# Expert results added to the output's rows by an indirect transfer, and X stored during the recurrence

## The edit

In the second pass each row of the experts' results is multiplied by half its gate on VectorE, in EO, and the indirect transfer adds it to the token's row of the output itself. The gate travels with the row in one more column (131 columns become 132). Rows whose number is no token's (4096 or more) fall outside the bound and are skipped. X is stored to the output piece by piece in the recurrence, each pair of tiles when the attention's output has been added to it; the first adding transfer waits for all of these stores. The reads of `token_rows`, the additions to X and the stores at the end go, and so do the gates by token of the second pass (`token_gates(1)`). The window of an expert starts at least one slot later, and its last slot is left out of the fourth transfer, which so has 127 rows in place of 128.

```diff
...
     x_v = x_d.rearrange("b (t p) d -> p (b t) d", p=P)
-    out_v = out.rearrange("b (t p) d -> p (b t) d", p=P)
-    DI = D + 3
+    out_v = out.rearrange("b (t p) d -> p b t d", p=P)
+    out_rows = out.rearrange("b l d -> (b l) d")
+    DI = D + 4
     SL = CAP // P
...
         brb, rev, eoffw = part(E), part(E), part(E)
-        rmask, trash, lane = part(TQ * E), part(NT), part(NT)
+        rmask, trash = part(TQ * E), part(NT)
         numbers = part(NT).bitcast(mybir.dt.int32)
...
         sidx = part(NT).bitcast(U32)
-        own = part(NT * E).rearrange("p (t e) -> p t e", e=E)
-        c0, taken = part(E), part(NT)
+        c0 = part(E)
         woff = part(E).bitcast(mybir.dt.int32)
...
                                  slots_d[k][ds(first, CAP), :].rearrange("(p s) d -> p (s d)", s=SL)).then_inc(s["rows_in"][e % 4], 16)
+
+                def store_tokens(o):
+
+                    sp.wait_ge(sem("attn_added"), o + 5)
+                    sp.dma_start(out_v[:, :, o, :], X[:, :, :].rearrange("p (b t) d -> p b t d", b=B)[:, :, o, 0:D]).then_inc(sem("tokens_stored"), 16)
                 if k:
...
                         load_ffn(1)
+                    for o in range(NO):
+                        store_tokens(o)
                     sp.wait_ge(sem("first_kept"), 2 * NO)
...
                     sp.wait_ge(sem("windows_ready"), 1)
-                    windows = [sp.value_load(woff[0:1, e:e + 1], min_val=2 * CAP * e, max_val=2 * CAP * e + CAP) for e in range(E)]
+                    windows = [sp.value_load(woff[0:1, e:e + 1], min_val=2 * CAP * e + 1, max_val=2 * CAP * e + CAP) for e in range(E)]
                 sp.wait_ge(s["scattered"], 16 * NT)
...
                     sp.wait_ge(s["returned"][r], 16 * SL * (k + 1) * (E // 4))
-                for grp in (turns if k == 0 else range(NG)):
+                if k:
+                    return
+                for grp in turns:
                     g4 = slice(grp * TG, grp * TG + TG)
...
             ffn_io(1)
-            with sp.Fori(0, NG) as g:
-                sp.wait_ge(sem("added1"), g * TG + TG)
-                sp.dma_start(out_v[:, ds(g * TG, TG), :], X[:, ds(g * TG, TG), 0:D]).then_inc(sem("out_in"), 16)
-            sp.wait_ge(sem("out_in"), 16 * NG)
+            sp.wait_ge(sem("tokens_stored"), 16 * NO)
...
                     one(g.memset(inc[1], 0.0))
-                    one(g.memset(lane, 1.0))
-                    one(g.memset(lane.rearrange("p (q l j) -> p q l j", l=B, j=TQ // B)[:, :, 0, :], 0.0))
                     one(g.iota(numbers.rearrange("p (q l j) -> p q l j", l=B, j=TQ // B), pattern=[[4 * P, NQ], [NO * P, B], [P, TQ // B]],
...
             one(g.iota(X[:, :, DI - 1:DI].bitcast(mybir.dt.int32), pattern=[[P, NT], [0, 1]], base=0, channel_multiplier=1))
+            one(g.memset(X[:, :, D + 2:D + 3], 0.0))
             make_consts()
...
                     pool.wait_ge(sem("back_zeroed"), 16 * E)
+                else:
+                    pool.wait_ge(sem("tokens_stored"), 16 * NO)
                 for e in range(E):
...
                     for c in range(SL):
+                        if k:
+                            rows = slice(0, P if c < SL - 1 else P - 1)
+                            g.indirect_dma_start(out_rows, bass.IndirectOffsetOnAxis(ap=XE[e % 4][rows, c, DI - 1:DI].bitcast(U32), axis=0),
+                                                 EO[e % 4][rows, c, :], None, bounds_check=N - 1, oob_is_err=False,
+                                                 compute_op=ALU.add).then_inc(s["returned"][e % 4], 16)
+                            continue
                         g.indirect_dma_start(back_d, bass.IndirectOffsetOnAxis(ap=XE[e % 4][:, c, DI - 1:DI].bitcast(U32), axis=0),
...
                                            op0=ALU.mult, op1=ALU.mult))
+                if k:
+                    did(v.tensor_scalar(column(k, Q, D + 2), lanes(gate[:, q], k), 0.5, None, ALU.mult))
                 dve_steps.wait()
...
-            def token_gates(k):
-
-                if k:
-                    did(v.tensor_tensor(own, rev.unsqueeze(1).to_broadcast([P, NT, E]), mrev.unsqueeze(2).to_broadcast([P, NT, E]), ALU.is_equal))
-                    dve_steps.wait()
-                    did(v.tensor_tensor(own, own, c0.unsqueeze(1).to_broadcast([P, NT, E]), ALU.mult))
-                    dve_steps.wait()
-                    did(v.tensor_reduce(taken, own, AX_X, ALU.add))
-                    dve_steps.wait()
-                    did(v.tensor_tensor(taken, taken, lane, ALU.mult))
-                    dve_steps.wait()
-                    did(v.tensor_tensor(slot, slot, taken, ALU.add))
-                    dve_steps.wait()
+            def token_gates():
+
                 did(v.tensor_scalar(keep, slot, CAP - 0.5, None, ALU.is_lt))
...
                     send(0, Q)
-                token_gates(0)
+                token_gates()
                 scale_weights()
...
                         dve.wait_ge(s["returned"][e % 4], 16 * SL * (k * E // 4 + e // 4))
-                    v.tensor_tensor(EO[e % 4], ps[4 + e % 2][:, :].rearrange("p (s d) -> p s d", s=SL),
-                                    fc[k].B2[:, e:e + 1, :].to_broadcast([P, SL, D]), ALU.add).then_inc(s["eout_ready"], 1)
+                    summed = v.tensor_tensor(EO[e % 4], ps[4 + e % 2][:, :].rearrange("p (s d) -> p s d", s=SL),
+                                             fc[k].B2[:, e:e + 1, :].to_broadcast([P, SL, D]), ALU.add)
+                    if k:
+                        did(summed)
+                        dve_steps.wait()
+                        v.tensor_tensor(EO[e % 4], EO[e % 4], XE[e % 4][:, :, D + 2:D + 3].to_broadcast([P, SL, D]),
+                                        ALU.mult).then_inc(s["eout_ready"], 1)
+                    else:
+                        summed.then_inc(s["eout_ready"], 1)
                     if e + 2 < E:
...
                 if k:
-                    for n in range(NG):
-                        gathered(n, n)
                     return
...
-                did(v.tensor_scalar(c0, ps[1][:, TQ * E:TQ * E + E * B].rearrange("p (e l) -> p e l", l=B)[:, :, 0], float(CAP), None, ALU.min))
+                did(v.tensor_scalar(c0, ps[1][:, TQ * E:TQ * E + E * B].rearrange("p (e l) -> p e l", l=B)[:, :, 0], float(CAP - 1), None, ALU.min))
                 dve_steps.wait()
                 v.tensor_tensor(woff, eoffw, c0, ALU.subtract).then_inc(sem("windows_ready"), 1)
-                token_gates(1)
```

## The computation

```python
def ffn(inputs, Wr, br, W1, b1, W2, b2):
    x = inputs.reshape(B * T, D)          # 4096 x 128
    C = N // E                            # 512
    probs = softmax(x @ Wr + br)
    gate, idx = max(probs), argmax(probs)
    mask = one_hot(idx, E)
    pos = (cumsum(mask, axis=0) * mask).astype(int32)
    mask = mask * (pos < C)
    gate = gate * sum(mask)
    combine = (gate * sum(mask) * one_hot(idx, E))[..., None] * one_hot(pos, C)
    expert_in = einsum('nd,nec->ecd', x, combine)
    h = relu(einsum('ecd,edf->ecf', expert_in, W1) + b1[:, None, :])
    eo = einsum('ecf,efd->ecd', h, W2) + b2[:, None, :]
    return einsum('ecd,nec->nd', eo, combine).reshape(B, T, D)

x = x + 0.5 * ffn(layernorm(x), ...)
x = x + attention(layernorm(x), ...)
x = x + 0.5 * ffn(layernorm(x), ...)
```

## Baseline

| | before |
|---|---|
| median of three runs | 571.73 us |
| profiled execution, its own time | 574.72 us |
| profiled execution, span | 573.0 us |
| PE busy | 353.5 us (62%) |
| DVE (VectorE) busy | 298.3 us (52%) |
| ACT (ScalarE) busy | 178.7 us (31%) |
| POOL (GpSimd) busy | 182.6 us (32%) |
| granted TensorE clock, mean | 0.823 |
| indirect transfers to the experts' slots (line 484), both passes | x64, 62.4 us, 975 ns each |
| indirect transfers to the tokens' rows (line 491), both passes | x64, 61.8 us, 966 ns each |

### Profiler output for the unedited kernel

How to read it: one execution, slowest core, us unless ns; L and a number is a source line. 1 busy time by engine, 2 the same in 40 slices (tenths; PEclk the granted TensorE clock), 3 DMA queues, 4 the chain that set the end, 5 groups by cost and what they waited for, 6 DMA issues and landing times. The chain is left out here.

```text
span 573.0 us, 19212 instructions
## 1 busy us (share of the span) xinstructions
PE 353.5 (62%) x8123; PEld 246.3 (43%) x8123; DVE 298.3 (52%) x1026; ACT 178.7 (31%) x310; POOL 182.6 (32%) x224
## 2 busy tenths in 40 slices
PE   5722166308959864985697764779998982045600
PEld 5711134204444443435344664368886772023400
DVE  7870133158638636552734491125788888323305
ACT  4522032104953232232224200234556444012200
POOL 5377257710121232122111404100000526707760
PEclk9999997757979967986797665689999996559865
DMA  8968324150040041005001403000000101123319
GB/s 249 292 219 224 98 60 117 56 156 1 0 104 17 2 110 50 1 2 137 25 0 32 128 1 95 22 4 2 0 1 1 39 30 41 52 89 97 94 50 289
DMA packets 44793, 42.74 MB, mean 75 GB/s; under 512 B 8973, under 2 KB 34081, under 8 KB 44737
## 3 DMA queue, kind: packets, MB, share of 16 engines
q1 hardware_dynamic: 40640, 33.46, 21.3%
q0 software_dynamic: 4096, 8.50, 4.5%
HBM read 22.48 MB, written 19.45 MB: 73 GB/s over the span
## 5 line engine op out<-in xcount | busy, mean ns | idle before, releaser
L484 POOL DMA_INDIRECT expert_rows<-X,KQ x64 | 62.4, 975 | 127.9 <-DVE KQ L1280 101.1
L680 PE MATMUL bank<-XNT,cw 128*128 (+1 forms) x192 | 88.7, 619 | 10.0 <-issue 9.3
L491 POOL DMA_INDIRECT token_rows<-W x64 | 61.8, 966 | 45.6 <-DVE W L1348 26.7
L680 PEld LDWEIGHTS bank<-XNT,cw 128*128 128x128 f32 x192 | 37.6, 199 | 56.9 <-issue 55.8
L640 PE MATMUL bank<-ident,W 128*128 128x128 f32 x64 | 13.4, 346 | 64.5 <-DVE W L1337 64.5
L1337 DVE TENSOR_SCALAR W<-W 128x128 f32<-128x128 f32 x64 | 18.1, 359 | 49.0 <-DMA W<-expert_rows 49.0
L640 PEld LDWEIGHTS bank<-ident,W 128*128 128x128 f32 x64 | 9.0, 173 | 78.1 <-issue 44.5
L702 PE MATMUL bank<-KQ 32*32 32x64 f32 x1024 | 28.5, 295 | 18.4 <-DVE VKA L1451 16.4
L702 PEld LDWEIGHTS bank<-KQ 32*32 32x32 f32 x1024 | 26.2, 159 | 20.8 <-issue 20.7
L812 PE MATMUL bank<-W 32*32 32x64 f32 x1024 | 27.9, 218 | 7.7 <-ACT W L1054 5.3
L1357 DVE SCALAR_TENSOR_TENSOR X<-XG,var,X 128x128 f32<-128x128 f32 x64 | 17.7, 347 | 27.4 <-DMA XG<-token_rows 27.4
(11 more groups left out here) (213 smaller groups left out, 784.8 us busy)
## 6 DMA issues: line engine op xcount, KB each, us to landing
expert_rows<-XG SPq DMA_DIRECT2D x21, 262.0 KB, 5.2
W<-expert_rows SPq DMA_DIRECT2D x16, 262.0 KB, 3.0
XG<-token_rows SPq DMA_DIRECT2D x16, 256.0 KB, 4.8
W<-gate_rows SPq DMA_DIRECT2D x32, 128.0 KB, 3.1
MX<-gate_rows SPq DMA_DIRECT2D x64, 64.0 KB, 2.2
X<-in_L_attn_hidden_states SPq DMA_DIRECT2D x4, 512.0 KB, 6.5
token_rows<-W SPq DMA_DIRECT2D x8, 256.0 KB, 4.8
out_x<-X SPq DMA_DIRECT2D x8, 256.0 KB, 3.3
```

Of the source, the lines that this page charges most:

```text
L484: g.indirect_dma_start(slots_d[k], bass.IndirectOffsetOnAxis(ap=sidx[:, Q * TQ + n:Q * TQ + n + 1], axis=0), X[:, t1, :], None).then_inc(s ...
L491: g.indirect_dma_start(back_d, bass.IndirectOffsetOnAxis(ap=XE[e % 4][:, c, DI - 1:DI].bitcast(U32), axis=0), EO[e % 4][:, c, :], None).th ...
L680: last = mm(ps[n % 4][:, :], cw[:, kind * KT + j, :], XNT[:, b, ds(s * 512 + j, 512)], start=j == 0, stop=j == KT - 1)
```

## Forecast, written ahead of the run

GpSimd, issuing 32 indirect transfers one after another, was taken to bound the last stretch. From 573.0, -15.9 + 0.7 + 0.7 = -14.5 us gave 557.2; allowing 3 us for adding transfers made 560.5 us, range 555.5 to 585.

## Measured

The edit cost 6.5% of the run time.

The changed kernel takes 611.42 us, the median of four runs (608.06 to 617.25), and the kernel before 572.41 us in the runs beside it. The ratio is 1.0654, with a 95% interval of 1.0592 to 1.0715: slower by 6.5%. One of the four runs, that of 617.25 us, fell in a slower state of the chip, and the ratio counts the other three. The profiled execution took 611.07 us, with a span of 609.3 us (573.0 before) and a mean granted clock of 0.794.

The account below looks back on a forecast made before the run.

Parts of the forecast that it names:

- GpSimd's time for a transfer: In the last stretch, GpSimd issues 32 indirect transfers one after another, 0.96 us of work every 1.26 us.
- the adding transfer, for which no row has a price: At the experts' results: it must also read the old row, with bounds checked; 3 us allowed in all.
- a later landing: Adding transfers land 1 to 2 us later, using up a 1.5 us slack, so a buffer's reload and the end come later.
- the strongest rival: GpSimd or DMA engines need 0.9 us more per adding transfer, 32 times: 29 us, giving 586; slower by over 1%: chance 0.25.
- the removed end: Reads, VectorE additions and SyncE stores after the last landing, from 557.1 to 573.0, go: 15.9 us saved.
- closing the program: At the kernel's end, an estimated 0.7 us of the 15.9 us stays.
- The stores in the recurrence: Stores of X move ahead of the scatter, where SyncE has little to do; priced at nothing.
- The multiplication by the gate: A second VectorE pass of about 0.7 us per expert; only the first expert's is on the path.

## Afterwards

### Why the prediction was wrong

**The main cause.** The changed kernel is slower because its indirect transfers, which GpSimd works off one after another at the end, became 2.5 times as dear: the mean went from 0.96 to 2.37 us, and the 32 of them from 40.27 to 85.28 us, 45.0 more. This is shown by two runs. With 128 rows in every transfer in place of 127 in each fourth, the kernel took 583.84 us in place of 611.42, so 27.6 us of the loss come from one missing row. With the addition taken away as well, it took 568.61 us, so the addition brings another 15.2. The two terms are 8 x 3.1 = 25 us and 32 x 0.6 = 19 us by the durations on GpSimd.

**The step that failed.** The prediction took GpSimd's time for a transfer over from the plain ones, 0.96 us every 1.26 us. For "the adding transfer, for which no row has a price", it allowed 3 us in all and thought of a later landing. The term was mis-sized, and it went by the wrong path: it is 45.0 us, and GpSimd's own time per transfer is what grew. Some 19 us of it are the addition's and some 25 are those of the row left out of each fourth transfer, which the prediction put at nothing without a word. The landing of a 128-row transfer did grow, from 2.3 us with plain writes to 3.2, and that cost no wait in the changed kernel, where the idle time before every transfer but the first is 0.30 us. A slower GpSimd also gives the others more time between experts.

**What the strongest rival had right.** The prediction named a dearer transfer on GpSimd as the way to a slower kernel, and worked out that 0.45 us more per transfer would eat the gain and 0.9 us would give 586 us. With the addition alone it was 0.6 us more, and that kernel took 583.84 us, 2% over the kernel before. By the prediction's sum 0.6 us more would give about 576; the rest is that the removed end was worth less (below). Its chance of 0.25 was too small for a cost that no row bounded while it counted 32 times.

**What was not seen at all.** The diff makes each fourth transfer one row shorter, and the prediction passed over it. That row was the greater part of the loss. 127 and 16 have no common divisor but 1; the trace counts 2048 packets for such a transfer where one of 128 rows has 144, GpSimd takes 4.70 us in place of 1.56, and the last one lands 11.0 us after its issue in place of 3.2. The row about the DMA engines and the packets from 598 us to the end of the changed kernel, when, but for the last packets of the transfer ahead of it (the first digit), only this transfer is under way:

```profile
DMA  6000000000000000123444434421110010000000
...
DMA packets 2115, 0.08 MB, mean 7 GB/s; under 512 B 1996, under 2 KB 2115, under 8 KB 2115
```

The share reaches four tenths of 16 engines, more than one engine could give, so the pieces are spread over many. The Trainium skill ("DMA: Bandwidth & Descriptors", section "Why a DMA increments its semaphore by 16 and not by 1") says that the number of engines is the largest up to 16 that divides the slowest dimension of both sides, and that 127 partitions get one; it names an exception for some direct copies only. This trace differs for an indirect transfer from GpSimd: many engines work, and it is the pieces that multiply. The measurement decides. With 124 rows in the fourth transfer there are 512 packets and 2.20 us.

**Why the addition costs GpSimd time.** The runs show that it does: 0.98 us plain and 1.56 adding, with the bound making no difference. A missing row costs 3.14 us more in an adding transfer and 1.58 in a plain one. If both are cut into the same pieces, a piece costs twice as much with the addition. That they are is not shown: a plain transfer of 127 rows makes 272 packets and an adding one 2048. The Trainium skill ("Collectives: The Full Stack", section "The bandwidth ceiling: the fold count and why AG ≠ RS ≠ AR") says of the reduce step of a collective that it needs two read descriptors for each chunk, one for each operand. The ratio of the two prices, 3.14 to 1.58, would fit that, but no view shows descriptors. And it can't be the whole cause: 0.8 ns more for each of 128 pieces is 0.1 us (an estimate from 3.14 and 1.58 us over 1904 further pieces), and the addition costs 0.58. The packets differ as well, 32 in a plain transfer of 128 rows and 144 in an adding one. Where the other 0.5 us go stays open.

**The removed end was worth less than predicted.** The prediction counted 15.9 us for the reads, additions and stores behind the last landing, less 0.7 for closing the program: 15.2. From the end of the last transfer on GpSimd to the end of the span the traces give 10.1 us less in the changed kernel, and 9.1 less with plain writes of 128 rows (17.23 less 8.17). In the changed kernel the late landing of the last transfer fills the place: GpSimd is through with it at 602.13, it lands at 608.4, and the span ends at 609.3. With plain writes of 128 rows it is GpSimd's drain, the instruction at its end that waits for its own work. In the kernel before, the drain ended at 563.7, 8.0 us after GpSimd's last transfer, and lay hidden behind the stores; with those plain writes it ends at 568.9, and the span at 569.2, though the last landing is at 562.3. So with the drain as it was, even free additions could have given no more here than 573.0 - 563.7 = 9.3 us, less the 0.3 or so that follow the drain. With plain writes of 128 rows the transfers themselves took 3.6 us longer than before (43.89 against 40.27), and the first began 1.6 us later, which leaves the 3.8 us between the spans, 573.0 and 569.2. By the timed runs the kernel with plain writes is 1.1% faster than the one before.

**What held.** The stores in the recurrence are free: TensorE's and VectorE's busy time between 400 and 475 us is the same to 0.1 us, and the first load of an expert's rows goes out at 503.75 where it was 503.83. The multiplication by the gate takes VectorE 0.69 us for each expert, as predicted (0.7), and only the first expert's lies on the path. The first transfer starts 1.35 us later; about half of that is this pass.

### What to carry to other kernels

An indirect transfer from GpSimd is priced by what GpSimd does for it, and an engine that works off 32 of them in a row multiplies each tenth of a microsecond by 32. So a form of the instruction that no row shows, an addition here, gets a wide range and not a small allowance. Its number of rows is best kept a multiple of 16, and a row more or less in the diff is a change to be priced like any other. Before the work behind an engine's last instruction is counted as a gain, look for that engine's drain: what was hidden behind that work is what the new end will wait for.

### What the runs showed of the hardware

- An indirect transfer whose number of rows is no multiple of 16 is cut along its rows: 1, 1, 4 and 16 pieces per row for 128, 112, 124 and 127 rows, by the packets of adding transfers, and 1.56, 1.5, 2.20 and 4.70 us on GpSimd. The rule of the greatest common divisor was made from these four counts and tried on no fifth. Without the addition, 127 rows take 2.56 us against 0.98 and make 272 packets against 32.
- An addition in the transfer costs GpSimd 0.58 us per 128 rows of 512 B, and about 0.9 us of landing (3.2 against 2.3). A bound on the index costs at most 0.02 us, and nothing beside an addition, though nearly half the bytes fall outside it (1.15 MB in the software queue with the bound, 2.10 without).
- GpSimd's drain ends late after indirect transfers of 128 rows: 8.0 and 7.9 us after GpSimd is through with the last plain one, and 5.6 us after the last adding one (575.71 to 581.3). With 127 rows it ends about 0.7 us after the landing, adding (608.4 to 609.1) and plain (572.1 to 572.8) alike; in the plain case that is 4.2 us after GpSimd's last transfer. Why it takes this long, and why it differs, stays open; nothing was run for it.
- While GpSimd works on a transfer of 127 rows, VectorE can slow down. In the changed kernel four scalings of an expert's rows took 3.74 us, and another time 3.44, where they take 1.11 to 1.35 otherwise:

```profile
537.94 1.11 DVE L1341 TENSOR_SCALAR W<-W 128x128 f32<-128x128 f32 x4 [13.78 <-DMA W<-expert_rows]
...
543.89 4.70 POOL L500 DMA_INDIRECT out_x<-W  x1 [0.30 <-issue]
544.87 3.74 DVE L1341 TENSOR_SCALAR W<-W 128x128 f32<-128x128 f32 x4 [1.49 <-DMA W<-expert_rows]
...
565.35 4.70 POOL L500 DMA_INDIRECT out_x<-W  x1 [0.30 <-DVE W L1357]
...
566.63 3.44 DVE L1341 TENSOR_SCALAR W<-W 128x128 f32<-128x128 f32 x4 [1.47 <-DMA W<-expert_rows]
```

  Both times the scalings end 0.02 us behind the transfer (548.61 and 548.59, 570.07 and 570.05). Beside transfers of 124 rows the four took 1.45 to 1.53 us, and 1.11 in the kernel with 128 rows in all. It cost no time here, since GpSimd never waited for it; the cause was not tried.
